# GroupNorm with channel and spatial gates: the shift of gated tiles added by accumulating transfers from GpSimd

### What is the reference?

```
def _L0_conv_ref(x, ...):                      # x is gn(x) here: (16, 64, 64, 512), 32 groups
    ch_wv = einsum('bhwc,cd->bhwd', x, ch_wv_w) + ch_wv_b
    ch_wq = softmax((einsum('bhwc,co->bhwo', x, ch_wq_w) + ch_wq_b).reshape(b, n, 1), axis=1)
    ch_wz = einsum('bnd,bno->bd', ch_wv, ch_wq)
    ch_wz = einsum('bd,dc->bc', ch_wz, ch_wz_w) + ch_wz_b
    channel_weight = sigmoid(layernorm(ch_wz) * ln_gamma + ln_beta)     # one per channel
    channel_out = channel_weight * x
    sp_wq = softmax(mean(channel_out @ sp_wq_w + sp_wq_b, axis=(1, 2)))
    sp_wz = einsum('bd,bnd->bn', sp_wq, channel_out @ sp_wv_w + sp_wv_b)
    return sigmoid(sp_wz) * channel_out                                 # one gate per token

out = x + _L0_conv_ref(gn(x), ...)
```

### What was edited?

The seven "d" tiles become "c" tiles, so that no tile is made ahead of its gate; the laid tiles are then 10 "b" and 18 "c". The shift of each of these 28 tiles is no longer added by an instruction of GpSimd: GpSimd issues a transfer from the shift's slot to the tile in x, with an accumulating add. Each shift slot has a semaphore of its own, which the transfer raises by 16; ScalarE waits on it before it writes the slot again, and the stores wait on it. There are five shift slots for three, which take the room of two of the slots of "d". The plans are new: the letters are the same, "d" and "e" don't occur.

```diff
-SHIFTS, GAINS, DIRECTS = 3, 2, 3
+SHIFTS, GAINS, DIRECTS = 5, 2, 1
 KINDS = (
-    ("aaaa", "bccd", "aaaa", "bbcd", "aaaa", "bccd", "aaaa", "bbcd"),
-    ("aaaa", "bccd", "aaaa", "bbcd", "aaaa", "bccd", "aaaa", "aaaa"),
+    ("aaaa", "bccc", "aaaa", "bbcc", "aaaa", "bccc", "aaaa", "bbcc"),
+    ("aaaa", "bccc", "aaaa", "bbcc", "aaaa", "bccc", "aaaa", "aaaa"),
 )
 PLANS = dict(
...
     act=(
-        "18L c 6L 2c 4L c 4L c 2k 2c 3k c 3k c 2g 4n g n c 2n g n c 2k 2n k 3n k 2n c 2k g 4n 2c k g k 3n c 2k n g n "
-        "2k g 3n g 2n g 2k n 2k 4n 2k g 2n 2k g 2n g 4n g 2k n 2k 4n g 2n 2k g 2k 2g"
+        "18L c 6L 2c 4L c 4L c 2k 2c 3k c g k c g 2k g c g 8n c 2n 2k 6n 2k n c n g n k 3n 2c g n k 3n c 2n 2k n k g "
+        "3n g 2n k 3n g n k g k n 2k 7n g 2k g 2k 3n g 6n g 2k 2n 2k 7n g 2k g 2k 2g"
     ),
     pool=(
-        "22L c 18L c 4d c 2d 2m 3s 2d s m c 3s m s m s 5d s d s m 2s 2m 3s m 3s 2m 2s"
+        "22L c 18L 2c s 3m 5s m c s m 2s m s 2m 4s m s m 2s 3m 4s 2m 4s 3m 3s"
     ),
 )
...
+        shifted = [sem(f"shifted_{n}") for n in range(SHIFTS)]
...
-                for done, kinds in ((shifted, SHIFTED), (finished_d, DIRECT)):
-                    here = [n for n, (i, k, t) in enumerate(kinds) if (i, k) == (image, q) and t < hi]
-                    if here:
-                        sp.wait_ge(done, here[-1] + 1)
+                for n, (i, k, t) in enumerate(SHIFTED):
+                    if (i, k) == (image, q) and lo <= t < hi:
+                        sp.wait_ge(shifted[n % SHIFTS], 16 * (n // SHIFTS + 1))
...
-                    g.tensor_tensor(dst, dst, shift_slot(n), ALU.add).then_inc(shifted, 1)
+                    pool.dma_start(dst, shift_slot(n), accum_op=ALU.add).then_inc(shifted[n % SHIFTS], 16)
...
                         if n >= SHIFTS:
-                            act.wait_ge(shifted, n - SHIFTS + 1)
+                            act.wait_ge(shifted[n % SHIFTS], 16 * (n // SHIFTS))
```

More of the change, by code:

```diff
@@ L73 @@
     pe=(
-        "17L c L c L c 4L c L t 8c 2L c L c L c 2L c 2L t 2c 2t c t 2c t c 2t x 2c x b c 2t x c x b 8c b c 2b c t c t "
-        "b c 2t 2b x 2c 2t x c b 2c 2b c b 2t x 2t x b 2t x b x 3b 2t 2b 2t b x b 2t x 2t x b x 3b 2t b 2t x 2b x 2b "
-        "2t b x b x 4b"
[3 rows of a table added]
     ),
     dve=(
[3 rows of a table removed]
+        "21L c 2L c L c 4L c 2L 2c L c 10L c 3L c 4L c L c 2L c L c 3L c L 6c h r c 2r c f 2c h f c 3r m 6r c 2f r c "
+        "m f m c f c 2r c f c f r m c h 2c f c 2f c r f 2r m 2r h m r f 2r f 3r f h f r f m 3f h 2f m f h m 3f m 2f h "
+        "4f h 4f"
     ),
     act=(
-        "18L c 6L 2c 4L c 4L c 2k 2c 3k c 3k c 2g 4n g n c 2n g n c 2k 2n k 3n k 2n c 2k g 4n 2c k g k 3n c 2k n g n "
-        "2k g 3n g 2n g 2k n 2k 4n 2k g 2n 2k g 2n g 4n g 2k n 2k 4n g 2n 2k g 2k 2g"
+        "18L c 6L 2c 4L c 4L c 2k 2c 3k c g k c g 2k g c g 8n c 2n 2k 6n 2k n c n g n k 3n 2c g n k 3n c 2n 2k n k g "
+        "3n g 2k n k 3n g n k g k n 2k 7n g 2k g 2k 3n g 6n g 2k 2n 2k 7n g 2k g 2k 2g"
     ),
     pool=(
-        "22L c 18L c 4d c 2d 2m 3s 2d s m c 3s m s m s 5d s d s m 2s 2m 3s m 3s 2m 2s"
+        "22L c 18L 2c s 3m 5s m c s m 2s m s 2m 4s m s m 2s 3m 4s 2m 4s 3m 3s"
     ),
@@ L222, in build @@
                              "returned", "finished_a"))
-        (row_dotted, tanhed, gated, shift_made, gain_b, gain_c, scaled_b, scaled_c, shifted, scaled_d, made_d,
+        (row_dotted, tanhed, gated, shift_made, gain_b, gain_c, scaled_b, scaled_c, scaled_d, made_d,
          finished_d) = (
             sem(n) for n in ("row_dotted", "tanhed", "gated", "shift_made", "gain_b", "gain_c", "scaled_b", "scaled_c",
-                             "shifted", "scaled_d", "made_d", "finished_d"))
+                             "scaled_d", "made_d", "finished_d"))
+        shifted = [sem(f"shifted_{n}") for n in range(SHIFTS)]
         xv = x.rearrange("b h w c -> b (h w) c").rearrange("b (p t) c -> b p t c", p=P)
@@ L303, in put_out @@
                     sp.wait_ge(finished_a, QUAD * TURNED.index((image, q)) + hi)
-                for done, kinds in ((shifted, SHIFTED), (finished_d, DIRECT)):
-                    here = [n for n, (i, k, t) in enumerate(kinds) if (i, k) == (image, q) and t < hi]
-                    if here:
-                        sp.wait_ge(done, here[-1] + 1)
+                for n, (i, k, t) in enumerate(SHIFTED):
+                    if (i, k) == (image, q) and lo <= t < hi:
+                        sp.wait_ge(shifted[n % SHIFTS], 16 * (n // SHIFTS + 1))
+                here = [n for n, (i, k, t) in enumerate(DIRECT) if (i, k) == (image, q) and t < hi]
+                if here:
+                    sp.wait_ge(finished_d, here[-1] + 1)
                 tiles = slice(q * QUAD + lo, q * QUAD + hi)
```

### What did one profiled run look like?

One profiled execution on the slowest core, in us unless ns is written; L12 is line 12 of the kernel. 1 busy time (PEld: TensorE's weight loads), 2 busy tenths in 40 slices (PEclk: granted clock), 3 DMA queues, 4 the chain that ended last, 5 costly groups with the idle time before them and its releaser, 6 DMA issues. The chain is left out here.

```text
span 175.7 us, 2927 instructions; the slowest of 8 cores (168.6 to 175.7 us)
## 1 busy us (share of the span) xinstructions
PE 138.1 (79%) x994; PEld 75.2 (43%) x994; DVE 133.9 (76%) x255; ACT 106.4 (61%) x178; POOL 113.2 (64%) x106
## 2 busy tenths in 40 slices
PE   4097766787898896699799999789886697888840
PEld 1020111142232552298645259459653674456420
DVE  4088899699998899935766869994999993873760
ACT  2526485775496170376636129699298699999410
POOL 3548999895679487005955733929999459559400
PEclk9999999999999999889855999999999699999995
DMA  3999999999999810000000008356082285586694
GB/s 101 256 304 321 321 352 343 347 338 299 331 296 330 335 43 0 0 0 0 4 0 0 0 4 330 149 231 250 2 366 112 123 354 242 239 330 269 272 379 190
DMA packets 7429, 35.86 MB, mean 204 GB/s; under 512 B 884, under 2 KB 1909, under 8 KB 3702
## 3 DMA queue, kind: packets, MB, share of 16 engines
q1 hardware_dynamic: 7414, 35.67, 56.2%
HBM read 18.89 MB, written 16.78 MB: 203 GB/s over the span
## 5 line engine op out<-in xcount | busy, mean ns | idle before, releaser
L355 POOL TENSOR_TENSOR prods<-xs,wq_all 128x512 f32<-128x512 f32 x40 | 50.0, 1285 | 15.6 <-DVE scores L770 8.4
L420 ACT ACTIVATE ring<-xs 128x1024 f32<-128x1024 f32 x32 | 32.2, 1049 | 21.9 <-DMA xs<-x 21.9
L398 POOL TENSOR_TENSOR xs<-xs,prods 128x512 f32<-128x512 f32 x21 | 28.6, 1372 | 16.2 <-DVE xs L936 11.7
L770 DVE TENSOR_REDUCE scores<-prods 128x64 f32<-128x1024 f32 x32 | 38.0, 1209 | 1.2 <-POOL prods L355 1.1
L927 DVE SCALAR_TENSOR_TENSOR xs<-bank,gate,xs 128x512 f32<-128x512 f32 x36 | 26.1, 744 | 8.4 <-ACT gate L498 4.1
L481 ACT ACTIVATE ring<-bank,wcol,ucol 128x512 f32<-128x512 f32 x36 | 26.4, 773 | 8.7 <-PE bank L695 5.4
L695 PE MATMUL bank<-ident,xs 128*128 128x128 f32 x144 | 23.8, 303 | 2.6 <-ACT ring L481 2.3
L730 PE MATMUL bank<-ident,ring 128*128 128x128 f32 x144 | 22.3, 290 | 4.5 <-DVE xs L927 4.4
L568 PE MATMUL bank<-ring,ones 128*32 128x512 f32 x128 | 18.1, 640 | 7.4 <-ACT ring L420 7.4
L907 DVE CUSTOM_DVE_ANT_0 junk<-xs,bank,wk_all 128x512 bf16<-128x512 f32 x28 | 20.8, 742 | 2.0 <-DVE tdot L907 1.7
L730 PEld LDWEIGHTS bank<-ident,ring 128*128 128x128 f32 x144 | 16.9, 148 | 11.5 <-DVE xs L927 6.6
(11 more groups left out here) (133 smaller groups left out, 162.5 us busy)
## 6 DMA issues: line engine op xcount, KB each, us to landing
xs<-x SPq DMA_DIRECT2D x15, 1024.0 KB, 20.7
out<-xs SPq DMA_DIRECT2D x14, 1024.0 KB, 4.4
out<-xs SPq DMA_DIRECT2D x8, 256.0 KB, 3.8
xs<-x SPq DMA_DIRECT2D x2, 512.0 KB, 5.7
wv<-ch_wv_w SPq DMA_DIRECT2D x1, 512.0 KB, 34.0
wz<-ch_wz_w SPq DMA_DIRECT2D x1, 512.0 KB, 31.2
wq<-sp_wq_w SPq DMA_DIRECT2D x1, 512.0 KB, 19.1
wv2t<-sp_wv_w_t SPq DMA_DIRECT2D x1, 512.0 KB, 19.2
```

Of the source, the lines that this page charges most:

```text
L355: g.tensor_tensor(prods[:, n % 2 * QUAD + t, :], xs[:, image, q * QUAD + t, :], wq_all[:], ALU.mult).then_inc(multiplied, 1)
L398: g.tensor_tensor(dst, dst, shift_slot(n), ALU.add).then_inc(shifted, 1)
L420: s.activation(ring[:, at:at + 2, :], xs[:, image, q * QUAD + 2 * half:q * QUAD + 2 * half + 2, :], ACT.Square).then_inc(squared, 1)
L770: v.tensor_reduce(scores[:, image, first:first + 2, 0:GROUPS], prods[:, at + 2 * pair:at + 2 * pair + 2, :].rearrange("p t (g e) -> p t g ...
```

### How long did it take before?

| what | value |
|---|---|
| median of 3 runs | 176.47 us (174.33 to 176.92) |
| time of the profiled execution | 177.74 us |
| span of its slowest core | 175.7 us (cores: 168.6 to 175.7) |
| PE busy | 138.1 us (79%) |
| DVE busy | 133.9 us (76%) |
| ACT busy | 106.4 us (61%) |
| POOL busy | 113.2 us (64%) |
| DMA traffic | 35.86 MB, mean 204 GB/s |
| POOL additions of a shift (L398) | 21, 28.6 us |
| POOL passes of "d" tiles (L376, L380) | 14, 17.8 us |
| DVE last step of "d" tiles (L944) | 7, 8.0 us |
| POOL multiplications by a gain (L387) | 11, 13.9 us |

### What happened to the run time?

The edit cost 7.7% of the run time.

The kernel after takes 189.84 us (median of 5 runs, 188.47 to 192.37), against 176.47 us before: a ratio of 1.077 (95% interval 1.069 to 1.085). It is slower by 13.4 us, and outside the range that was forecast.

The account below looks back on a forecast made before the run. After 105 us ScalarE, VectorE and TensorE share the work, and ScalarE would be full from there on. To 176.5 us came 2 us, for ScalarE's surplus and remaining waits, giving 178.5 us, range 173 to 185.

Parts of the forecast that it names:

- slower was held the likeliest of the three: Whole kernel: slower by over 2% had chance 0.43, within 2% 0.37, faster by over 2% 0.20.
- The price of a transfer: Shift transfers beside the stores: 28 x 0.26 = 7.3 MB, DMA engines half idle until 145 us, nothing added in likeliest case.
- A landing of 3.8 us: Shifts of the laid tiles: each takes about 3.8 us, as a 256 KB store does, instead of 1.37 us.
- The last two quads are turned ones, so that most of this hides: End of the kernel: most of the transfers' cost hides, so 0 us likeliest, up to 6 us in the upper range.
- ScalarE's load: 105 to 165 us: 14 activations, 10.0 us, into 9.1 us idle; 1 us surplus and 1 to 2 us waits.
- The opposite way: Up to 145 us: VectorE paces, half its 8.0 us relief comes off, giving 172.5 us; faster by over 2% had 0.20.
- GpSimd's relief buys little: Late in the stage: 14 passes and 21 additions of 1.37 us leave GpSimd, which wasn't what ended the waits.
- the upper range: After 105 us: late shifts hold slots and ScalarE with them, adding up to 6 us; range ends at 185 us.

### Why was the prediction wrong?

The direction was right: slower was held the likeliest of the three. The time wasn't: 178.5 us with 173 to 185 us was forecast, and 189.84 us was measured. The 13.4 us over the 176.5 us of the kernel before have two causes of like size. The first is the further work of the seven tiles that are no longer made ahead of their gate, above all ScalarE's 14 activations: with the shifts added by GpSimd in place of the transfers the kernel took 184.1 us, 7.6 us more than before, and the kernel before with nothing but the 14 activations added took 184.1 us as well. The second is the accumulating transfers, which fill the DMA engines from 105 us until just before the last stores: they put 5.8 us on top (189.8 against 184.1 us), where plain copies of the same bytes from the same queue gave 183.1 us. Each of the two is worth some 5% by itself (ratios to the kernel before of 1.044 for the 14 activations alone and 1.050 for transfers alone in the kernel before), and both together gave 7.7%, so they can't simply be added. What the kernel ends on has changed with it: before, every core ended 5.1 to 6.1 us after VectorE's last result; after, VectorE was done on every core before the last nine stores could leave, and the end came 10.1 to 10.7 us after the first of these, which had waited for the last shift to land.

- **The price of a transfer was taken from its bytes, and this step failed most.** The prediction counted 28 x 0.26 = 7.3 MB beside the stores, saw the engines half idle until 145 us, and added nothing in the likeliest case. An accumulating transfer of 256 KB holds all 16 engines for 1.52 us, a plain copy of it for 0.70 us and a store for 0.67 us. 28 of them are 42.7 us beside 43.0 us of stores, 85.7 us in a stretch of 92. With plain copies in their place the kernel took 183.1 us, inside the range that was forecast.
- **A landing of 3.8 us was assumed for a shift, and that failed with it.** It took 7.7 us in the median and up to 12.0 us, since the engines were full; a plain copy took 4.0 us in the median, close to the assumption. The Trainium skill ("DMA: Bandwidth & Descriptors", section "SWDGE vs HWDGE vs iDMA") says that an engine takes the queues of the two kinds in turn; no run here shows it, as the shares of 46.4% and 46.7% are totals of what was issued. By the same page's fit for one transfer from GpSimd (section "Anatomy of one DMA", 2.0 us and the bytes at 436 GB/s) 256 KB would take an estimated 2.6 us; the shortest landing here was 3.7 us for an accumulating transfer and 2.3 us for a plain copy.
- **"The last two quads are turned ones, so that most of this hides" failed.** The prediction took it that after 165 us only the last turned quad was left to store. But nine stores leave in the kernel before from 164.56 us on: that of the last laid quad and the eight quarter stores of two turned quads. There is one queue of stores and it keeps its order. The last shift was issued at about 165 us and had landed at 176.3 us, and until then the eight quarter stores stood behind the store that needed it. With that store moved to the end of the queue the kernel took 188.3 us, 1.6 us less and hardly clear of the scatter, with the engines full to the end; so the engines' own time is the larger share.
- **ScalarE's load was named, but its size was wrong.** The term was 10.0 us of work into 9.1 us of idle time between 105 and 165 us, with 1 us left over and 1 to 2 us of waits, of which the sum took 2. It measured 6.6 us where the 14 activations were added to the kernel before (184.1 against 177.5 us), and 3.7 to 5.5 us between cores of a like granted clock of TensorE; the rest goes with a lower clock. ScalarE did only 1.6 us more in those 60 us on the slowest core and pushed 5.6 us behind them. In the kernel before, 5.9 of its 9.1 us of idle time were waits for TensorE's results and 3.0 us for VectorE's, and with the new work put in 7.5 us of idle time remained. The reading, argued and not tested, is that the added work, in order on the same engine, delays these results as well: idle time on an engine that is one link of a loop isn't room.
- **The opposite way, that VectorE's relief would pay, didn't come.** It was priced at 172.5 us, half a microsecond below the range itself. VectorE did 7.1 us less up to 145 us (28.5 against 35.6), and its last result still came 5.6 us later.
- **That GpSimd's relief buys little was right for the outcome, and only in part for the reason.** With the additions on GpSimd the kernel took 184.1 us and with plain copies issued by it 183.1 us. But VectorE's last result, in the median of the eight cores of one execution of each kernel, came at 171.2 us with the copies, at 171.6 us with accumulating transfers and eight more slots, and at 174.0 us with the additions: the relief is some 2.5 us there. In the kernel after nothing of it reached the end, because slots were held and because the last stores waited for the landing in any case.

That slots would be held too long, and ScalarE with them, was the mechanism given for the upper range, at up to 6 us. It was in the chain of waits (9.97 us in one piece, though ScalarE stood idle for landings for only 2.7 us), but it wasn't the wall: with eight more slots that piece went, VectorE ended 2.7 us sooner, and the kernel took 190.9 us. What stays open is why the two causes together cost other than their sum, and how the loop of ScalarE, TensorE and VectorE turns added work into delay.

### What carries over to other kernels?

Price a transfer by the time that it takes from all the DMA engines, per kind of operation, and add up that time over the stage in which it runs; bytes alone don't tell it, and a share of 0.5 in a window says for how long the engines are free, not how many bytes of another kind will fit. When work is added to an engine with idle time, ask what ends its waits: an engine that waits inside a loop with others can push most of the added work behind the stage. If a chain of waits shows a long landing, look at the share of the DMA engines and at how long the waiting engine was really idle before adding buffers; with full engines more buffers only made the line longer here. And look for what the end hangs on, in every core, before and after: here it moved from the last result to the last landing, so that gains ahead of the last result no longer counted.

### What did the runs show of the hardware that wasn't expected?

- An accumulating transfer between two places in SBUF cost 1.52 us of all 16 engines for 256 KB (1.54 us in the kernel before with 21 of them), 2.2 times a plain copy's 0.70 us, and has 144 packets where the copy has 80.
- GpSimd was held for 1105 ns in the mean by the issue of an accumulating transfer and for 563 ns by that of a copy; its own addition of the tile takes 1276 ns, so the first saves it little.
- GpSimd's multiplications beside the accumulating transfers took 1498 ns in the kernel after and 1415 ns in the kernel before with 21 of them, and 1276 and 1279 ns in the kernels without them and with copies. One line of each kernel's page shows it, the one with copies here:

```profile
L390 POOL TENSOR_TENSOR xs<-xs,prods 128x512 f32<-128x512 f32 x18 | 22.6, 1279 | 3.9 <-ACT prods L536 3.7
```

- SyncE takes 6.96 us to issue nine stores in a row, 0.77 us each, so a queue that was held has a tail of its own even when all its data are ready.
- In the kernel after the DMA engines were nearly done at 174.3 us (a share of 0.25 from 174 to 175 us and 0.02 in the next), but the last shift counted as landed only at 176.3 us: some 2 us in which next to nothing moved and nine stores stood waiting.
